# Unread matmuls on TensorE in the first iteration of an attention and graph-cell kernel

### What is the reference?

```python
x = x + attention(_layernorm(x), Wq, bq, Wk, bk, Wv, bv, Wo, bo)      # 16 heads of 8
x = x + cell(_layernorm(x), ew, act_w, We, be, fWq, fWk, fWv, fWo, ln_g, ln_b)

# cell: six nodes, each
q = ew[c, 0] * (nodes[in_q] @ We[eq] + be[eq])
k = ew[c, 1] * (nodes[in_k] @ We[ek] + be[ek])
v = ew[c, 2] * (nodes[in_v] @ We[ev] + be[ev])
o = _mha(q, k, v, Wq[c], Wk[c], Wv[c], Wo[c])                          # 8 heads of 16
nodes[c] = act_w[c] * o + q

# attention and _mha
scores = q @ k.T / sqrt(dh);  w = softmax(scores);  out = (w @ v) @ Wo
```

### Which lines change?

A helper issues matmuls of the fp32 identity with 512 columns of the normalised input into `acc`, and nothing reads their result. In iteration -1 ten of them stand ahead of slot 8, before the wait for the loaded operands, and one stands behind the two maxima's products of each of the slots 8 to 31.

```diff
@@ -934,6 +934,11 @@
                 last.then_inc(s["scores_ready"], 1)
 
+            def occupy(times):
+
+                for n in range(times):
+                    pe.matmul(acc[:, :], ident[:, :], xhat_turned[0][:, 0:512], start=True, stop=True)
+
             def max_scores(g, pair, u, half):
 
@@ -1008,6 +1013,8 @@
                     step, at = maximum_at(g, n)
+                    if g == G0 + 1 and n == SLOTS - LEAD:
+                        occupy(10)
                     if has_max_at(g, n) and at % 16 == 0:
                         pe.wait_ge(aug_loaded[at // 16], aug_value(step - 1, pair))
@@ -1034,6 +1041,8 @@
                             if has_max_at(g, n):
                                 max_scores(g, pair, 2 * n + half, k)
+                        if g == G0 + 1 and has_max_at(g, n):
+                            occupy(1)
                     for t in pv_slots(g, n):
                         pv(g, pair, t)
```

### What does the profiler show before the change?

How to read it: one execution, slowest core, us unless ns; L and a number is a source line. 1 busy time by engine, 2 the same in 40 slices (tenths; PEclk the granted TensorE clock), 3 DMA queues, 4 the chain that set the end, 5 groups by cost and what they waited for, 6 DMA issues and landing times.

```text
span 3088.2 us, 85255 instructions
## 1 busy us (share of the span) xinstructions
PE 2994.8 (97%) x36592; PEld 1191.4 (39%) x36592; DVE 2533.3 (82%) x2357; ACT 2392.9 (77%) x4655; POOL 833.5 (27%) x759
## 2 busy tenths in 40 slices
PE   6999999999999999999999999999999999999997
PEld 2222222222334444444444444444444444444432
DVE  6888888888778888888888888888888888887882
ACT  2688888888777778777777777787777877777777
POOL 6231324324123231223221222321232312232212
PEclk6799999999999999999999999999999999999999
DMA  3323322234433434433434333444334344334301
GB/s 103 98 63 82 81 73 75 57 103 107 101 92 91 96 93 107 98 95 82 107 91 117 92 97 86 100 97 110 89 86 102 95 107 93 96 86 103 75 25 37
DMA packets 165488, 277.05 MB, mean 90 GB/s; under 512 B 40699, under 2 KB 72315, under 8 KB 164966
## 3 DMA queue, kind: packets, MB, share of 16 engines
q1 hardware_dynamic: 164006, 270.42, 35.4%
q10 hardware_dynamic: 1104, 1.18, 0.1%
HBM read 185.93 MB, written 85.95 MB: 88 GB/s over the span
## 4 chain that ended last, share of the span: by engine, by line
PE 88%; ACT 5%; DVE 4%; issue 1%; DMA 1%; POOL 1%; SPq 0%; ACTq 0%; POOLq 0%; DVEq 0%
PE acc L965 28%; PE sc L933 27%; PE ring L945 23%; PE sc L904 5%; ACT probs L1162 4%; DVE mx L1503 3%; PE sc L900 2%; PE ring L914 2%; ACT ctx_t L1209 0%; POOL xhat L1307 0%; PE ring L924 0%; PE sc L852 0%; DMA res_sb<-resid 0%; PE sc L882 0%; DVE node_t L1445 0%
## 5 line engine op out<-in xcount | busy, mean ns | idle before, releaser
L1503 DVE TENSOR_REDUCE mx<-ring 128x1 f32<-128x1024 f32 x2048 | 2428.4, 1220 | 465.4 <-PE ring L945 455.5
L1162 ACT ACTIVATE probs<-sc 128x512 f32<-128x512 f32 x4096 | 2150.6, 603 | 520.5 <-PE sc L933 515.6
L945 PE MATMUL ring<-k_aug,q_aug 96*32 96x512 bf16 (+1 forms) x13312 | 1559.2, 382 | 28.7 <-DVE mx L1503 14.9
L933 PE MATMUL sc<-q_aug,k_aug 99*32 99x512 bf16 (+1 forms) x13312 | 1533.2, 380 | 33.7 <-ACT probs L1162 24.9
L965 PE MATMUL acc<-probs,v_sb 128*32 128x512 f32 x8192 | 1073.4, 595 | 4.0 <-ACT ctx_t L1209 3.9
L933 PEld LDWEIGHTS sc<-q_aug,k_aug 99*32 99x32 bf16 (+1 forms) x13312 | 420.3, 95 | 910.9 <-ACT probs L1162 527.3
L945 PEld LDWEIGHTS ring<-k_aug,q_aug 96*32 96x32 bf16 (+1 forms) x13312 | 416.9, 96 | 534.5 <-DVE mx L1503 258.7
L480 POOL CAST msp<-mx 128x32 bf16<-128x32 f32 x64 | 13.4, 210 | 1263.8 <-DVE mx L1503 1263.8
L965 PEld LDWEIGHTS acc<-probs,v_sb 128*32 128x32 f32 x8192 | 237.8, 109 | 227.6 <-issue 83.5
L480 POOL CAST ksp<-k 128x1024 bf16<-128x1024 f32 (+1 forms) x31 | 32.1, 1035 | 821.9 <-ACT k L1183 821.6
L1279 POOL TENSOR_TENSOR ctx_t<-ctx_t,rden_b 128x2048 f32<-128x2048 f32 x31 | 141.4, 4560 | 45.7 <-DMA rden_b<-rdens 45.7
(11 more groups left out here) (144 smaller groups left out, 927.5 us busy)
## 6 DMA issues: line engine op xcount, KB each, us to landing
k_aug<-parts_k SPq DMA_DIRECT2D x288, 128.0 KB
q_aug<-parts_q SPq DMA_DIRECT2D x288, 128.0 KB
parts_k<-ksp SPq DMA_DIRECT2D x24, 768.0 KB, 4.5
parts_q<-qsp SPq DMA_DIRECT2D x24, 768.0 KB, 3.6
res_sb<-resid SPq DMA_DIRECT2D x32, 512.0 KB, 6.8
xv<-xt SPq DMA_DIRECT2D x31, 512.0 KB, 5.4
rden_b<-rdens SPq DMA_DIRECT2D x248, 64.0 KB, 2.3
xk<-xt SPq DMA_DIRECT2D x30, 512.0 KB, 3.5
```

Of the source, the lines that this page charges most:

```text
L933: last = pe.matmul(bank[m, :], k_aug[rows, g % 2, h, 128 * kc + m.start:128 * kc + m.stop], q_aug[rows, g % 2, h, 512 * qh:512 * qh + 512] ...
L945: last = pe.matmul(region[m, half, :], q_aug[rows, par, h, 128 * qb + m.start:128 * qb + m.stop], k_aug[rows, par, h, 512 * half:512 * hal ...
L1162: act.activation(probs[:, n % PRING, score_head(g, n, j), :], bank, ACT.Exp).then_inc(s["exp_done"], 1)
L1503: dve.tensor_reduce(mx[:, at // 16, at % 16 // 2, h:h + 1], region, AX.XY, ALU.max).then_inc(free, 1)
```

### What were the times without the change?

| | before |
|---|---|
| time, median of 3 (range) | 3087.85 us (3085.39 to 3089.03) |
| profiled execution, time | 3089.97 us |
| profiled execution, span | 3088.2 us |
| TensorE busy (share of the span) | 2994.8 us (97%) |
| VectorE busy | 2533.3 us (82%) |
| ScalarE busy | 2392.9 us (77%) |
| mean granted TensorE clock | 0.985 |

### Faster or slower?

The edit cost 0.69% of the run time.

The kernel became slower: 3114.80 us (median of 7 runs, 3102.22 to 3118.97) against 3088.11 us (7 runs, 3085.39 to 3096.75). The ratio is 1.0069, with a 95% interval of 1.0056 to 1.0083 (it is not the quotient of the two medians, which is 1.0086).

A forecast was written before the change was run, and what follows sets the result against it. In the first 110 us VectorE's maxima were taken to set the pace, delayed by TensorE at a low clock. Of 20.1 us of waits nearly 13 hang on the clock, some 10 return, less about 2: net 8, 3080 us (3074.5 to 3087).

The forecast's parts named there:

- 24 more, one per slot: Iteration -1, slots 8 to 31: besides the ten ahead, 24 dummy matmuls, one in each slot, off the path.
- One dummy of 0.46 us: TensorE in a slot at the high clock: one 512-column fp32 dummy costs 0.46 us, from six projections in 2.76 us.
- budget of 1.5 us for a slot: TensorE at the high clock: four products (at most 1.04 us) plus one 0.46 us dummy, against 2.36 us of maxima.
- Nearly 13 us hang on the clock, some 10 return: VectorE's 20.1 us of waits, 30 to 125 us: nearly 13 us due to the low clock, some 10 regained.
- The clock falls once more and is back some ten us later, at a cost of about 2 us: Just before the operands the clock falls, dummies having ended 4.6 us ahead; the denser stream lifts it some ten us later.
- Dummies of 0.98 us: Until the clock rises again, each dummy takes 0.98 us at the low clock, costing about 2 us together.
- The rest of the program only moves: Behind the changed stretch, the rest of the program only starts earlier, with net 8 us gained ahead of it.
- The strongest way to a slower end: Clock stays 0.50 all iteration; dummies lengthen TensorE-limited slots by up to 0.98 us, about 15 us: 3103 us; slower 0.11.

### Why was the prediction wrong?

The prediction was 3080 us, from 3074.5 to 3087; the kernel took 3114.80 us. The main cause of the loss is the 48 unread matmuls behind the maxima: TensorE works through them in order, they take 1.06 us each even at the high clock, and so a maximum's round on TensorE takes 1.59 us where VectorE needs 1.22 us. With them taken out, and the ten ahead of the operands left in, the kernel took 3087.76 us (ratio to the kernel before 0.9989); with 24 of them, one in a slot, 3086.28 us (1.0000); with 96 of them 3144.21 us (1.0180). VectorE's wait for filled regions, from 32 us to the first score, was 16.0 us before, 15.8 us with none of the dummies behind the maxima, 16.6 us with 24, 37.2 us with 48 and 70.0 us with 96. From 48 to 96 the time grew by 41.4 us (taking of the change the two runs with a mean clock of 0.999), close to 48 times the 0.86 us by which the round grew in the trace. In those two runs the loss was 14.7 us; in the five others, with a mean clock of 0.994 to 0.996, it was about 13 us more, which goes with stretches at the low clock, where the round took 2.96 us.

- **"24 more, one per slot": wrong.** The dummies were to be one in each of the slots 8 to 31. The call stands inside the loop over the two halves of a slot, so there are 48, one behind each maximum. This step failed first: it halved the cost.
- **"One dummy of 0.46 us" at the high clock: wrong.** The row of six matmuls in 2.76 us, from which the price came, is three projections of two records each. One fp32 matmul of 512 columns takes 0.86 us behind another (the ten took 8.85 us, not 4.6) and 1.06 us between bf16 products. The budget of 1.5 us for a slot was 2 x (0.53 + 1.06) = 3.18 us, against 2.36 us of maxima: not off the path, but the path itself. The count of records could have been read from the kernel, which issues three projections there.
- **"Nearly 13 us hang on the clock, some 10 return": wrong even with one dummy in a slot.** With 24 dummies the clock was at 1.00 from 50 us on, and the first score came at 101.8 us, where it came at 101.3 us before. A slot with a transpose took 2.71 us, and without dummies at half the clock 2.74 us. What the clock gave, the dummies took. What the high clock would give with no dummies behind the maxima, no run shows.
- **The clock falls once more and is back some ten us later, at a cost of about 2 us: right on the fall, for another reason, and wrong on the cost.** It did not fall ahead of the operands, since the ten lasted 8.85 us and left a gap of 0.52 us. It fell at about 40 us, behind a gap of 1.75 us in which TensorE waited for ScalarE to free a projection's bank, and was back at 53 us. "Dummies of 0.98 us" at the low clock were 2.01 us, and the stretch's cost was mis-sized with them: the two runs of the change whose mean clock was 0.999 are about 13 us shorter than the five others.
- **The rest of the program only moves: right, with the other sign.** It was to start earlier; the first score came 24.0 us later and the last 24.1 us later.
- **The strongest way to a slower end, 3103 us with the clock at 0.50 throughout:** the time went that way without that mechanism; in the change the clock was high for most of the iteration. The mechanism itself appeared when the dummies were cut to 128 columns: the clock stayed at 0.50 to about 140 us, and the kernel took 3119.89 us.

Open is the exact share of the fall at 40 us in those 13 us. From the first product behind it to the sixth (39.71 to 54.91 us) the change took 15.20 us, and the same six with the clock at 1.00, in a variant with two more dummies in that gap, 8.85 us, so about 6.4 us are its own. The same trace shows a second fall at about 129 us, in iteration 0; what that one costs was not measured by itself.

### What carries over to other kernels?

Unread work that is to keep an engine's clock up costs its own length wherever the next wanted instruction stands behind it in the same queue, so price it by the engine's round between two releases of its consumer, in full and at both clocks, and put it only into waits that are longer than it is. Count records per matmul before dividing a group's busy time: the fp32 matmuls of 512 columns here show two, the transposes one. Read the loop level at which a call stands before pricing it.

### What did the runs show of the hardware?

A granted clock of 0.50 can hold through records without a gap (the ends of matmuls are modelled, so short waits may hide in them): with dummies of 128 columns behind the maxima TensorE was busy 10.00 of 10.00 us in each window from 40 to 140 us, all at 0.50, while with dummies of 512 columns in the same places it rose to 1.00 after 13 us.

An fp32 dummy of 512 columns took 0.86 us behind another of its kind (a second one lengthened the round from 1.59 to 2.45 us) and 1.06 us between products that use 48 of the array's rows. The Trainium skill, in "TensorEngine Tiling (Array Packing)", section "Key Properties", says that a change of the tiling mode drains TensorE. The difference of 0.20 us in these traces agrees with that, but no run here took the mode change, or the loading of the dummy's weights, away by itself.

Products of two maxima that use different rows of the array (the kernel puts them in rows from 0 and from 64) ran together: four took 0.61 us where two took 0.60 us at the high clock. The Trainium skill says the same in "TensorE: Matmul & The Clock Gate", section "Why this matters for your kernels": matmuls of a small contraction in distinct row groups run concurrently.
